# Gated delta-rule layer with a mixture of experts: convolutions over two PSUM banks, the last merge level in turns, norms by parts

**Profiler page.** How to read it: one execution, slowest core, us unless ns; L and a number is a source line. 1 busy time by engine, 2 the same in 40 slices (tenths; PEclk the granted TensorE clock), 3 DMA queues, 4 the chain that set the end, 5 groups by cost and what they waited for, 6 DMA issues and landing times.

```text
span 1291.1 us, 26021 instructions
## 1 busy us (share of the span) xinstructions
PE 1177.4 (91%) x9720; PEld 898.3 (70%) x9720; DVE 950.9 (74%) x2193; ACT 706.4 (55%) x1632; POOL 403.7 (31%) x424
## 2 busy tenths in 40 slices
PE   5669999999999999999999999999999998929994
PEld 3338786877777777777786868686868777826563
DVE  5867878878787878797878787878787874463446
ACT  1656757485757565666666576666666654301110
POOL 2412343333434343424243424333333223310000
PEclk9889999999999999999999999999999998868998
DMA  1330303121121212121203030303030104000100
GB/s 56 94 74 18 75 18 70 23 48 44 37 55 17 75 18 70 20 70 21 70 18 74 17 75 9 83 9 84 9 83 9 34 10 116 1 1 13 37 24 33
DMA packets 173292, 55.29 MB, mean 43 GB/s; under 512 B 108304, under 2 KB 173072, under 8 KB 173168
## 3 DMA queue, kind: packets, MB, share of 16 engines
q1 hardware_dynamic: 173168, 53.62, 17.8%
HBM read 46.11 MB, written 7.47 MB: 42 GB/s over the span
## 4 chain that ended last, share of the span: by engine, by line
PE 64%; DVE 20%; ACT 11%; issue 2%; POOL 1%; SPq 1%; DMA 0%; POOLq 0%; DVEq 0%; ACTq 0%
DVE yv L1166 10%; PE bank L625 9%; PE bank L614 8%; PE bank L672 6%; PE bank L736 6%; PE bank L843 5%; PE bank L658 5%; PE bank L688 5%; PE bank L702 4%; PE bank L711 3%; PE bank L597 3%; ACT v L921 3%; PE bank L600 3%; ACT yqk L895 2%; PE bank L854 2%; PE bank L724 2%
## 5 line engine op out<-in xcount | busy, mean ns | idle before, releaser
L473 POOL TENSOR_TENSOR Xm<-Xm,gz 128x512 f32<-128x512 f32 x64 | 81.4, 1272 | 293.7 <-DVE Xm L1312 190.9
L1166 DVE SCALAR_TENSOR_TENSOR yv<-bank,convT,yv 128x511 f32<-128x511 f32 (+2 forms) x192 | 140.1, 744 | 32.6 <-ACT yv L889 28.1
L441 POOL TENSOR_TENSOR dec<-dec,below 128x1024 f32<-128x1024 f32 x32 | 74.9, 2362 | 267.5 <-DMA dec<-decay_rows 267.5
L1166 DVE SCALAR_TENSOR_TENSOR yqk<-bank,convT,yqk 128x511 f32<-128x511 f32 (+2 forms) x192 | 141.7, 746 | 6.5 <-ACT yqk L889 2.0
L736 PE MATMUL bank<-Wo,xT 128*128 128x256 f32 x512 | 122.6, 383 | 14.2 <-ACT xT L985 12.9
L614 PE MATMUL bank<-xnT,Wqk 128*128 128x512 f32 x256 | 121.8, 601 | 6.6 <-DVE yv L1166 6.6
L614 PE MATMUL bank<-xnT,Wv 128*128 128x512 f32 x256 | 123.9, 619 | 2.5 <-DVE attn L1202 2.5
L625 PE MATMUL bank<-Wz,xnT 128*128 128x256 f32 x512 | 122.5, 383 | 0.0
L736 PEld LDWEIGHTS bank<-Wo,xT 128*128 128x128 f32 x512 | 93.3, 190 | 34.3 <-ACT xT L985 14.9
L1285 DVE SCALAR_TENSOR_TENSOR w_<-bank,scal,v 128x128 f32<-128x128 f32 x192 | 54.1, 344 | 70.1 <-PE bank L672 70.1
L625 PEld LDWEIGHTS bank<-Wz,xnT 128*128 128x128 f32 x512 | 96.0, 193 | 12.0
(11 more groups left out here) (182 smaller groups left out, 2443.5 us busy)
## 6 DMA issues: line engine op xcount, KB each, us to landing
dec<-decay_rows SPq DMA_DIRECT2D x32, 512.0 KB, 6.5
Wqk<-L_attn_W_qkvz_dram SPq DMA_DIRECT2D x16, 256.0 KB, 7.7
Wv<-L_attn_W_qkvz_dram SPq DMA_DIRECT2D x16, 256.0 KB, 2.8
Wz<-L_attn_W_qkvz_dram SPq DMA_DIRECT2D x16, 256.0 KB, 3.0
Wo<-L_attn_W_out_dram SPq DMA_DIRECT2D x16, 256.0 KB, 3.3
raw_blocks<-nmat SPq DMA_DIRECT2D x128, 16.0 KB, 1.7
nblk<-raw_blocks SPq DMA_DIRECT2D x16, 128.0 KB, 2.0
inv_blocks<-tblk SPq DMA_DIRECT2D x16, 128.0 KB, 1.7
```

Of the source, the lines that this page charges most:

```text
L441: po.tensor_tensor(rows, rows, below[:].unsqueeze(1).to_broadcast([P, M // 2, P]), ALU.add).then_inc(s["masked"], 1)
L473: po.tensor_tensor(by_chunk(core, c), by_chunk(core, c), by_chunk(gz, c), ALU.mult).then_inc(s["x_gated"], 1)
L1166: t = d.scalar_tensor_tensor(y_[:, back:], ring_a[j % 4][:, 0:S - back], tap_of(TAPS - 1 - back, h, j), y_[:, back:], ALU.mult, ALU.add)
```

**Timings so far.**

| what | value |
|---|---|
| time, median of three runs | 1291.34 us (1289.5 to 1293.25) |
| the profiled execution | 1292.83 us, span 1291.1 us |
| TensorE matmuls, busy | 1177.4 us (91%) |
| VectorE, busy | 950.9 us (74%) |
| ScalarE, busy | 706.4 us (55%) |
| GpSimd, busy | 403.7 us (31%) |
| chain that ended last | TensorE 64%, VectorE 20%, ScalarE 11% |

**Task.**

```python
# one layer, float32; B=2, S=512, H=256; 16 q/k heads, 32 v heads, D=128, chunks of the recurrence
x = x + layernorm(attn(layernorm(x)))
x = x + layernorm(ffn(layernorm(x)))

# attn, for each q/k head (two v heads each)
q, k, v, z = split(hidden @ W_qkvz);  b, a = split(hidden @ W_ba)
mixed = silu(causal_conv(concat(q, k, v), 4 taps))
beta = sigmoid(b);  g = -exp(A_log) * softplus(a + dt_bias)
q, k = l2norm(q) / sqrt(D), l2norm(k)
# per chunk: decay = tril(exp(g_i - g_j)), M = -tril(k_beta k^T * decay, -1)
T = inverse(I - M);  v_new = T v_beta;  k_cum = T (k_beta * exp(g))
# in order over the chunks
vn = v_i - k_cum_i @ state
out = (q_i * exp(g_i)) @ state + (q_i k_i^T * decay) @ vn
state = state * exp(g_last) + (k_i * exp(g_last - g_i))^T @ vn
x = rmsnorm(out * silu(z)) * norm_weight;  return x @ W_out

# ffn: softmax router over 8 experts, the best 2 weighted, plus a shared expert of width 256
h_e = silu(x @ w_gate[e]) * (x @ w_up[e])
return sum_e combine_e * (h_e @ w_down[e]) + shared(x)
```

**Modification.** Taps, convolutions and Silu take two PSUM banks with one instruction. The steps x64 and u128 are issued in turns, two of the four groups of each side by side. The last output of a head is issued in the next body behind a projection. The attention matrix is written ahead of the merge matrix. The first norm is done by halves of the units, the norms of the border by chunks (three chunks ahead of the last output), and the last norm by groups of two units; the two tiles of the shared expert accumulate in one PSUM group.

```diff
-        bank = [ctx.enter_context(nc.psum_tensor(f"bank{i}", [P, 512], F32)) for i in range(8)]
+        banks = [ctx.enter_context(nc.psum_tensor(f"banks{i}", [P, 2, 512], F32)) for i in range(4)]
+        bank = [banks[i // 2][:, i % 2] for i in range(8)]
...
+            def last_level(n, lower, upper_):
...
+                if lower is not None:
+                    pe.wait_ge(s["t2_ready"], n * 2 + lower // 2 + 1)
+                    free_b(pe, n, jx)
+                if upper_ is not None:
+                    drained_from_b(pe, n, step_job("x64", upper_))
+                    free_b(pe, n, ju)
+                for i in range(4):
+                    if lower is not None:
+                        m = 4 * lower + i
+                        mx = pe.matmul(ring_b[jx % 4][64:P, i * 64:(i + 1) * 64], nmat[0:64, m, 64:P], T1[0:64, m],
                                        start=True, stop=True)
...
+                    if upper_ is not None:
+                        m = 4 * upper_ + i
+                        mu = pe.matmul(ring_b[ju % 4][0:64, i * 64:(i + 1) * 64], Xm[64:P, m, 0:64], U1[64:P, m],
                                        start=True, stop=True)
...
                     proj(h, 4)
+                if n:
+                    output(n - 1, 3)
+                if more:
                     proj(h, 5)
...
-                merge("x64")
+                last_level(n, 0, None)
+                last_level(n, 1, None)
+                last_level(n, 2, 0)
+                last_level(n, 3, 1)
                 if more:
                     gram(h, 2)
-                merge("u128")
-                if more:
                     gram(h, 3)
+                last_level(n, None, 2)
+                last_level(n, None, 3)
...
             def qk_by_token(h, i):
 
                 free_a(pe, h, TR_QK, i)
-                pe.wait_ge(s["act_done"], h * 8 + i + 1)
+                pe.wait_ge(s["act_done"], h * 4 + i // 2 + 1)
...
+            for g in range(4):
+                pe.wait_ge(s["f_h"], (FT - 1) * 2 + g // 2 + 3)
+                pe.wait_ge(s["f_y"], (FT - 2) * 4 + g + 1)
+                for x_ in range(2):
+                    u = 2 * g + x_
+                    for i in range(2):
+                        mm = pe.matmul(bank[4 + g][:, x_ * H:(x_ + 1) * H], hT[i][:, u * P:(u + 1) * P],
+                                       w_down_of[i], start=(i == 0), stop=(i == 1))
+                mm.then_inc(s["f_down"], 1)
...
+            def tap(h, jp):
+
+                filled_a(a, h, QKJ if jp < 2 else VJ, 2 * (jp % 2) + 1)
+                a.activation(pair_of(h, jp), banks[jp % 2][:], ACT.Copy, scale=tap_of(TAPS - 1, h, 2 * jp)
                              ).then_inc(s["tap_done"], 1)
...
+            def conv(h, jp):
+
+                d.wait_ge(s["tap_done"], h * 4 + jp + 1)
+                ds = Steps(d, s["conv_step"], h * CONV_STEPS + 2 * jp)
+                y_ = pair_of(h, jp)
                 for back in range(1, TAPS):
                     if back > 1:
                         ds.wait()
+                    t = d.scalar_tensor_tensor(y_[:, :, back:], banks[jp % 2][:, :, 0:S - back],
+                                               tap_of(TAPS - 1 - back, h, 2 * jp), y_[:, :, back:], ALU.mult, ALU.add)
                     if back < TAPS - 1:
                         ds.did(t)
                     else:
+                        t.then_inc(convolved[jp % 2], 1)
...
+            def border(n):
...
+                for c in range(CH - 1):
+                    drained_from_b(d, n, out_job(n, c))
+                marks = [spread(early, acc, moments)]
+                shift(early, 1, moments, rstd, shift1)
+                d.wait_ge(s["x_loaded"], 32)
+                first_sum(early)
+                accumulate(n, 3)
+                drained_from_b(d, n, out_job(n, 3))
+                marks.append(spread(late, acc, moments))
+                marks.append(spread(early, X, moments2))
+                shift(late, 2, moments, rstd, shift1)
+                first_sum(late)
+                marks.append(spread(late, X, moments2))
+                shift(early, 3, moments2, rstd2, shift2)
+                shift(late, 4, moments2, rstd2, shift2)
...
+            def last_norm(g):
+
+                units, at = (2 * g, 2 * g + 1), slice(2 * g, 2 * g + 2)
+                d.wait_ge(s["f_down"], (FT - 2) * 4 + g + 1)
+                ep.did(d.tensor_tensor(acc[:, at], acc[:, at], bank[4 + g][:].rearrange("p (x h) -> p x h", x=2), ALU.add))
...
+            last_norm(0)
+            last_norm(1)
+            second_sum(0)
+            last_norm(2)
+            second_sum(1)
+            last_norm(3)
+            second_sum(2)
+            second_sum(3)
...
-            sp.wait_ge(s["layer_done"], 1)
-            sp.dma_start(of, X).then_inc(s["out_stored"], 16)
+            for g in range(4):
+                sp.wait_ge(s["layer_done"], g + 1)
+                sp.dma_start(of[:, 2 * g:2 * g + 2], X[:, 2 * g:2 * g + 2]).then_inc(s["out_stored"], 16)
```

More of the change, by code:

```diff
@@ L367, in _, with rstd_of @@
                               sw_up[:, cs].rearrange("(k p) h -> p k h", p=P), sw_down[cs, :])
-            sp.wait_ge(s["layer_done"], 1)
-            sp.dma_start(of, X).then_inc(s["out_stored"], 16)
[L371 to L379, removed]
-            steps.wait()
[L381 to L395, removed]
+            for g in range(4):
+                sp.wait_ge(s["layer_done"], g + 1)
+                sp.dma_start(of[:, 2 * g:2 * g + 2], X[:, 2 * g:2 * g + 2]).then_inc(s["out_stored"], 16)
+            sp.wait_ge(s["out_stored"], 64)
+        def rstd_of(po, steps, dst, var, half):
+            steps.did(po.tensor_scalar(dst, var, 1.0, LN_EPS, ALU.mult, ALU.add))
+            steps.wait()
+            steps.did(po.tensor_tensor(dst, dst, half, ALU.pow))
         @blk.gpsimd
@@ L410, in _ @@
             st_.wait()
+            assert st_.k == PRO_EARLY, st_.k
+            for hf in range(2):
+                po.wait_ge(s["pro_dve"], PRO_NORM * hf + 2)
+                rstd_of(po, st_, rstd[:, hf * CH:(hf + 1) * CH], moments[:, hf * CH:(hf + 1) * CH, 1],
+                        minus_half[:, 0:CH])
             st_.did(po.tensor_scalar(below[:], upper[:], -MASKED, MASKED, ALU.mult, ALU.add))
@@ L516, in _, with first_norm, of @@
             ep = Steps(po, s["ep_pool"])
-            for done in EP_NORMS:
-                po.wait_ge(s["ep_dve"], done)
-                rstd_of(po, ep)
+            def first_norm(mark, lo, hi, mo, rs):
+                def of(t):
+                    return t.rearrange("p (b c) -> p b c", b=B)[:, :, lo:hi]
+                po.wait_ge(s["ep_dve"], EP_MARKS[mark])
+                rstd_of(po, ep, of(rs[:]), of(mo[:, :, 1]), of(minus_half[:, 0:UNITS]))
+            first_norm(0, 0, CH - 1, moments, rstd)
+            first_norm(1, CH - 1, CH, moments, rstd)
+            first_norm(2, 0, CH - 1, moments2, rstd2)
+            first_norm(3, CH - 1, CH, moments2, rstd2)
+            for g in range(4):
+                po.wait_ge(s["ep_dve"], EP_COMB + EP_LAST * g + 3)
+                rstd_of(po, ep, rstd[:, 2 * g:2 * g + 2], moments[:, 2 * g:2 * g + 2, 1], minus_half[:, 0:2])
         @blk.tensor
@@ L563, in merge_step @@
                 if step == "x16" and g == 0:
-                    pe.wait_ge(s["nmat_done"], (n + 1) * 4)
+                    for q in range(4):
+                        drained_from_a(pe, n, GRAM, q)
                     pe.wait_ge(s["t0_loaded"], (n + 1) * 16 * NB)
@@ L796, in body @@
                         v_by_token(h, i)
-                output(n, 3)
+                else:
+                    output(n, 3)
             proj(0, 0)
@@ L818, in _ @@
             body(NK - 1, 1, False, False)
[L821 to L828, removed]
+            ready = 0
+            for part in (range(0, CH - 1), range(CH - 1, CH)):
+                for c in part:
+                    for u in (c, CH + c):
+                        ready += 1
+                        if c < CH - 1:
+                            pe.wait_ge(s["x2_normed"], ready)
+                        else:
+                            pe.wait_ge(s["x2_late"], u // CH + 1)
+                        for k in range(KT):
+                            mm = pe.transpose(bank[2 * k + u // CH][:, c * P:(c + 1) * P], lin_x()[:, u, k * P:(k + 1) * P],
+                                              ident[:])
+                mm.then_inc(s["ep_pe"], 1)
+            pe.wait_ge(s["ep_act"], 2)
+            pe.wait_ge(s["ep_dve"], EP_XN2)
             pe.wait_ge(s["router_loaded"], 16)
@@ L863, in _ @@
             gate_up(FT - 1, 1)
-            down(FT - 2, 0)
-            down(FT - 1, 1)
+            for g in range(4):
+                pe.wait_ge(s["f_h"], (FT - 1) * 2 + g // 2 + 3)
[6 more added lines that the diff above has]
+                mm.then_inc(s["f_down"], 1)
         @blk.scalar
@@ L872, in _ @@
```

(210 more changed lines are left out.)

129 lines of the change are left out of this document (72 added, 57 removed).

**Estimate beforehand.** Sixteen bodies fill most of the span, each a loop of TensorE matmuls, ScalarE Silus and tap, and VectorE convolutions. Bodies -3, border -11.5, end -5, prologue -4 us: 1291.3 - 23.5, about 1268 us, range 1252 to 1283.

**Effect.** New time over old: 1.0128, so slower.

The changed kernel takes 1310.41 us (median, 1309.21 to 1311.33) against 1292.30 us before, measured beside it: 1.0128 times, 95% interval 1.0098 to 1.0157. It is slower by about 18 us.

The account below looks back on a forecast made before the run.

Parts of the forecast that it names:

- a body to -0.2 us: Each of the sixteen bodies of about 66 us: gains and losses net about -0.2 us, -3 us in all.
- the last level in turns: Last merge level in a body, 2.07 us per half: half runs beside the other half, about 1.0 us off.
- pair of convolutions: VectorE's convolutions in a body: two-bank instructions lose some fixed cost, an estimated 0.4 us per pair.
- the longer tap: First tap on ScalarE in a body: gets about 0.35 us longer.
- the release of two banks at once: Transpose three waits for both convolutions of its pair; it, a merge step and transpose four come after: about 1.8 us lost.
- The late output fills a wait that is not on the loop: Last output of a head, issued in the next body: fills a TensorE wait off the loop; no size given.
- The prologue: Start of the kernel: the earlier first norm and wider taps save 4 us.
- Border and end: Border, three of four chunks normalized early: -11.5 us; end, norm by groups, split sum and smaller store: -5 us.
- convolutions that save nothing per element: Strongest way to slower: paired convolutions hold up every body by 2 us, about 1303 us; chance of slower 0.03.

**Why the prediction was wrong.**

The prediction was 1268 us, 24 us faster. The kernel became 18 us slower, 1310.41 us.

**The main cause.** TensorE now stands still 3.15 us in one piece ahead of the third transpose, in each of the 15 bodies that prepare a next head (before: 0.70 and, later, 0.44). This costs twice.

The first price is the clock. In that wait or within 2 us behind it the granted clock falls from 1.00 to 0.50, in every body and not in about every other as before. What runs behind it runs at 1.2 GHz: in one body the transposes took 1.12 us for 0.66, the merge step 1.92 for 1.20. With three useless matmuls per body put into the wait, and nothing else altered, the bodies came from 68.25 to 66.76 us and the kernel to 1288.18 us, 22 us less and 0.6% faster than before the change. The Trainium skill ("TensorE: Matmul & The Clock Gate", section "HAM oscillation — how this bites in real kernels") describes a loop whose every pass waits, loses the clock and starts again at half rate; this trace agrees, with 0.50 granted behind the wait.

The second price is the later release itself. At the full clock throughout, a body took 66.02 us before the change and 66.76 us with the wait filled. With the second pair of v released one bank at a time and the rest of the change kept, bodies that kept the full clock took 65.64 us, 1.1 us less. Together the two prices are what a body grew by: 1.49 us (66.77 to 68.25), of which 0.74 us are a longer loop at the full clock and the rest is more time at the lower clock (1.49 us per body after the change, on average 0.75 before). Thirteen bodies make 19.3 us of it; the start of the kernel adds 11.7 us, and the last stretch with border and end gives back 13.9.

**Where the step failed.** The prediction summed a body to -0.2 us: about 1.0 us off by the last level in turns, 0.4 us per pair of convolutions, against 0.35 us for the longer tap and 1.8 us for the release of two banks at once. With the two pairs that a body has, these terms add up to +0.35 us, not to -0.2, and at the full clock it became +0.74. The chains of a body before and of one with the wait filled show where. From the Silus of q and k to the transposes that the chain goes through, the changed kernel gains 1.0 us (13.82 us for 14.80): 0.6 us per pair (3.91 us for three two-bank instructions; before, 4.50 for six) and 0.2 us on the Silus, less 0.4 us for the tap of v. From there to the recurrence it loses 1.0 us (9.76 us for 8.72): the third transpose and the merge step behind it now follow the wait, and the last level gains 0.5 us in place of 1.0 (1.07 + 0.20 + 1.15 + 1.07 = 3.49 us on the chain after; before, 2.00 + 2.00), since half of it still runs alone and one copy of ScalarE is waited for. The remaining 0.7 us come up to the next Silus; 0.4 of them are the tap of q and k, which stands on the chain too and was not in the sum.

The other half had no term at all: a wait of TensorE also sets the speed of what comes behind it. The trace of the kernel before would have allowed it, though the rows on record did not show it: bodies alternated between 66.0 and 67.4 us, and the long ones had their Gram matrices at 2.94 us in place of 1.99.

**"The late output fills a wait that is not on the loop."** This failed too. Put alone into the kernel before, the late output cost 23 us (1316.08 us). Before the change, TensorE waited 0.86 us at that output, then 0.70 and 0.44 at the transposes. Without the first wait TensorE only comes sooner to the next ones, which end with VectorE's work: 0.18, 0.48 and 1.51 us close together, and the clock falls in every body (68.35 us). The idle time was moved, not filled.

**The parts interact.** With one-bank operations and the output back in its place, the kernel with the rest of the change takes 1273.15 us, near the forecast, but by a way that was not forecast. Each of the two parts added to it alone brings the bodies from 66.13 to above 68 us: the late output with one bank 68.31, two banks with the output in its place 70.05 us. Together they give 68.25.

**The prologue.** Forecast at -4 us, it cost time: the second block copy came 11.7 us later. With one-bank operations it came 3.2 us later, so 8.4 us of it belong to the two-bank operations. The trace shows how: the last two projections of q and k of head 1 need the pair of banks that VectorE frees only behind the inversion, TensorE waits 10.03 us for it, and then takes 6.75 us where the same eight instructions took 3.67 us earlier in the run; the two-bank tap waits for all of it. Of the other 3.2 us, 3.1 are there 32 us into the run: with the first norm done by halves, the matmuls of the gate projection took 7.09 us for 3.79 (last section).

**Border and end.** -11.5 and -5 us were forecast, 16.5 us in all. From the fifteenth block copy to the end the kernel gained 13.9 us; one body that lost 2.7 us (68.38 us for 65.67) stands in that, so what follows the sixteenth copy gained 16.6 us. That the sum fits is in part luck. From the last output product to the router the kernel gained 9.2 us (15.75 us for 24.93), and from the router's end to the end of the kernel 3.5 us (118.15 for 121.65). The router's own matmuls gained 2.0 us (4.94 us for 7.00), because they met a granted clock of 0.73 in place of 0.50, and the last body 1.8 us; neither was forecast.

**The chances.** The forecast named a slower outcome by convolutions that save nothing per element, 1303 us, at 0.03. They do save, 1.28 us for 1022 columns against 0.75 us for 511. Slower came by the release of two banks and TensorE's clock, and the clock had no chance set aside.

**What to carry to other kernels.**

A wait of a busy TensorE in a loop is to be priced twice: by what it adds to the loop, and by the matmuls behind it, which may run at the lower clock; here bodies that alternated between 66.0 and 67.4 us showed beforehand that the loop was close to losing it. Removing a wait from an engine that is not the pace of the loop moves the idle time to its next wait, and it can be worse there. Merging two releases into one takes fixed cost off the engine that releases, but the engine behind it gets its first piece later: split the piece that the next engine waits for (here 17 us, 1310.41 to 1293.39).

**Not expected of the hardware.**

In one run the same wait of 1.55 us ahead of the same transpose was followed by the lower clock in most bodies (67.9 to 68.0 us) and by the full clock in a few (65.64 us). What tells these bodies apart is open.

The granted clock does not always show in the record. In the first 28 us it is given as 1.00 in both traces, yet the 32 matmuls of the gate projection took 3.79 us before and 7.09 us after. The first entry of the clock in the trace stands at 15.8 us before and at 26.8 us after; ahead of it the trace has none. Before, 3.56 us of transposes ran ahead of them in one piece; after, 1.94 and 1.97 us with 2.57 us of idle time between. TensorE's timeline before, then after:

```profile
12.44 3.56 PE L533 MATMUL bank<-ident,v 128*128 128x128 f32 x16 [12.44 <-DVE v L386]
15.93 0.69 PE L538 MATMUL bank<-ident,xT 64*128 64x64 f32 x4
16.78 3.79 PE L546 MATMUL bank<-U,xnT 128*128 128x64 f32 x32 [0.16 <-DVE xnT L1109]
```

```profile
9.52 1.94 PE L571 MATMUL banks<-ident,v 128*128 128x128 f32 x8 [9.52 <-DVE v L1201]
14.03 1.97 PE L571 MATMUL banks<-ident,v 128*128 128x128 f32 x8 [2.57 <-DVE v L1201]
15.93 0.75 PE L576 MATMUL banks<-ident,xT 64*128 64x64 f32 x4
16.60 7.09 PE L586 MATMUL banks<-U,xnT 128*128 128x64 f32 x32
```
